# Output projection started head by head, and the down projection's activation loads moved to one DMA queue

### Which function is being tuned?

```python
def _L0_attn_ref(Q_input, Wq, Wk, Wv, Wo):          # Q_input (4, 4096, 2048) f32
    Q = (Q_input @ Wq).reshape(b, s, 16, 128)
    K = Q_input @ Wk
    V = Q_input @ Wv
    scores = jnp.einsum('bshd,btd->bhst', Q, K) * SCALE
    attn = jax.nn.softmax(scores, axis=-1)
    head_out = jnp.einsum('bhst,btd->bshd', attn, V)
    return head_out.reshape(b, s, 2048) @ Wo

def _L0_ffn_ref(x, w_gate, w_up, w_down):           # hidden size 8192
    gate = jnp.einsum('bsd,hd->bsh', x, w_gate)
    up = jnp.einsum('bsd,hd->bsh', x, w_up)
    return jnp.einsum('bsh,dh->bsd', jax.nn.silu(gate) * up, w_down)

x = _layernorm(x + _L0_attn_ref(x, Wq, Wk, Wv, Wo))
x = _layernorm(x + _L0_ffn_ref(x, w_gate, w_up, w_down))
```

### What was edited?

Two edits. In the output projection, the wait for all 16 heads ahead of the first matmul becomes one wait for each head, in the first accumulation group, and a full wait ahead of the second group. In the down projection, all loads of `gat_hbm` are issued from the sync queue, with the semaphores as they were; the scalar queue issues none.

```diff
-        r.w("tensor", "s_hoevac", (qc + 1) * 16)
         attrot = [stA[:, 0:256], stA[:, 512:768], stB[:, 0:256], stB[:, 512:768]]
...
+                first_grp = (dc == 0 and qt == 0)
                 for f in range(16):
+                    if first_grp:
+                        r.w("tensor", "s_hoevac", qc * 16 + f + 1)
                     r.do("tensor",
...
+                if dc == 0 and qt == 1:
+                    r.w("tensor", "s_hoevac", (qc + 1) * 16)
...
             par_g = gl % 2
-            gq = "sync" if par_g == 0 else "scalar"
             if gl < 2:
-                r.w(gq, "d_gw0", 16 * 8 * 16)
-                r.w(gq, "d_gw1", 16 * 8 * 16)
-                r.w(gq, "sD1_g", 32)
+                r.w("sync", "d_gw0", 16 * 8 * 16)
+                r.w("sync", "d_gw1", 16 * 8 * 16)
+                r.w("sync", "sD1_g", 32)
             else:
-                r.w(gq, "s_down", (pos_g - 1) * 2)
-            r.do(gq,
+                r.w("sync", "s_down", (pos_g - 1) * 2)
+            r.do("sync",
                  (lambda tc2=tc2, par_g=par_g: (lambda e: e.dma_start(
                      AP(RB, par_g * 16384,
```

### What does the profiler show before the change?

The page is one execution under the profiler, slowest core; times in us unless marked ns, Lnnn a source line. Parts: engine busy times, 40 slices in busy tenths (PEclk is TensorE's granted clock), DMA queues, the critical chain, the costliest instruction groups (busy, mean ns, idle before and its releaser), DMA issues.

```text
span 6495.6 us, 64999 instructions; the slowest of 8 cores (6465.8 to 6495.6 us)
## 1 busy us (share of the span) xinstructions
PE 4905.7 (76%) x27039; PEld 2517.7 (39%) x27328; DVE 710.9 (11%) x1027; ACT 1372.5 (21%) x1542; POOL 135.0 (2%) x255
## 2 busy tenths in 40 slices
PE   3999979979988996899998999994544544544523
PEld 3852242242242233344443444443434443443523
DVE  0211121121112111000000000000000000000011
ACT  0036636636636641000000000000000000000012
POOL 0000010010010000000000000000000000000000
PEclk9999989989999998999999999997777777777766
DMA  7110050050032015322223222225565556556564
GB/s 123 34 23 1 1 130 1 1 119 12 1 64 67 1 27 130 68 59 59 53 50 80 59 56 50 51 46 151 147 171 147 148 148 166 139 152 168 143 191 157
DMA packets 290287, 550.59 MB, mean 85 GB/s; under 512 B 48848, under 2 KB 145104, under 8 KB 270288
## 3 DMA queue, kind: packets, MB, share of 16 engines
q0 software_dynamic: 23984, 177.23, 15.0%
q1 hardware_dynamic: 160352, 186.71, 9.9%
q10 hardware_dynamic: 105664, 182.47, 9.9%
HBM read 608.21 MB, written 90.18 MB: 108 GB/s over the span
## 4 chain that ended last, share of the span: by engine, by line
PE 63%; DMA 23%; SPq 6%; ACT 2%; DVE 2%; issue 2%; another core or an unknown queue 1%; ACTq 1%; DVEq 0%; POOL 0%; POOLq 0%
DMA RB<-gat_hbm 15%; PE stB L672 10%; PE stA L663 9%; PE sr L431 8%; PE ho L423 7%; SPq L701 6%; PE ho L800 4%; PE sr L800 4%; PE stA L469 4%; PE stB L469 4%; DMA gat_hbm<-RE 3%; PE stA L800 2%; DMA RC<-wo_h 2%; PE stB L800 2%; DMA RC<-r_hbm 2%
## 5 line engine op out<-in xcount | busy, mean ns | idle before, releaser
L672 PE MATMUL stB<-RB,RC 128*128 128x512 bf16 x4015 | 925.7, 381 | 83.7 <-DVE RE L691 79.2
L663 PE MATMUL stA<-RB,RD 128*128 128x512 bf16 x4012 | 924.5, 381 | 49.3 <-ACT RE L682 30.8
L800 PE MATMUL ho<-RA,RB 128*128 128x256 bf16 x2816 | 334.8, 284 | 383.4 <-DMA RB<-gat_hbm 383.4
L672 PEld LDWEIGHTS stB<-RB,RC 128*128 128x128 bf16 x4096 | 400.0, 98 | 573.5 <-issue 100.5
L486 ACT ACTIVATE PTB<-stA 128x1024 bf16<-128x1024 f32 x512 | 524.7, 1025 | 408.0 <-PE stA L469 408.0
L431 PE MATMUL sr<-PTB,ONE 128*1 128x512 bf16 x2048 | 608.7, 378 | 0.0
L423 PE MATMUL ho<-PTB,RE 128*128 128x512 bf16 x1992 | 601.7, 381 | 4.2 <-issue 1.3
L663 PEld LDWEIGHTS stA<-RB,RD 128*128 128x128 bf16 x4096 | 399.4, 98 | 525.0 <-issue 51.9
L800 PE MATMUL sr<-RA,RB 128*128 128x256 bf16 x2688 | 317.1, 283 | 367.6 <-DMA RB<-gat_hbm 367.6
L486 ACT ACTIVATE PTB<-stB 128x1024 bf16<-128x1024 f32 x512 | 524.2, 1024 | 185.3 <-PE stB L469 185.2
L682 ACT ACTIVATE RE<-stA 128x512 f32<-128x512 f32 x256 | 152.8, 597 | 1697.9 <-PE stA L663 1397.1
(11 more groups left out here) (80 smaller groups left out, 2215.0 us busy)
## 6 DMA issues: line engine op xcount, KB each, us to landing
RC<-wo_h POOLq DMA_DIRECT2D x32, 1024.0 KB, 10.4
RD<-wg_h POOLq DMA_DIRECT2D x32, 1024.0 KB, 8.0
RC<-wu_h POOLq DMA_DIRECT2D x32, 1024.0 KB, 13.6
gat_hbm<-RE SPq DMA_DIRECT2D x256, 128.0 KB, 12.5
RA<-wd_h POOLq DMA_DIRECT2D x8, 4096.0 KB, 29.9
RC<-xt_h POOLq DMA_DIRECT2D x16, 1024.0 KB, 9.8
RA<-xn_h POOLq DMA_DIRECT2D x128, 128.0 KB, 5.2
y1f_hbm<-RA SPq DMA_DIRECT2D x16, 1024.0 KB, 9.3
```

Source lines behind the costliest of these rows:

```text
L663: (lambda i=i, j=j, g=g, tc=tc, gb_off=gb_off: (lambda e: e.matmul(stA[:, gb_off:gb_off + 512], wg_ap(g % 2, i * 256 + j * 128, i * 256 + ...
L672: (lambda i=i, j=j, g=g, tc=tc, gb_off=gb_off: (lambda e: e.matmul(stB[:, gb_off:gb_off + 512], wu_ap(g % 2, i * 256 + j * 128, i * 256 + ...
L800: (lambda e: e.matmul(db, gat_sb(par_g, ht * 256 + tsub * 128, ht * 256 + (tsub + 1) * 128), wd_sb(dc % 2, ht * 256, (ht + 1) * 256), star ...
```

### How long did it take before?

| what | us |
|---|---|
| time, median of 3 runs (6497.24 to 7240.59) | 6965.64 |
| the profiled execution's own time | 6497.24 |
| its span on core 0, the slowest (the cores: 6465.8 to 6495.6) | 6495.6 |
| TensorE busy, whole span | 4905.7 |
| TensorE busy, from 4396 us to the end (2,100 us, the down projection) | 966.19 |
| first matmul of the output projection (L514) held by the vector engine's product (L397), 4 times | 7.9 |

### What happened to the run time?

Change in run time: -9.1%.

The kernel became faster: the ratio to the kernel before is 0.9095, with a 95% interval of 0.9063 to 0.9127. The profiled execution took 5930.31 us, where the one of before took 6497.24 us.

The account below looks back on a forecast made before the run. The down projection was taken to become bound by the DMA engines: 1,213 us of transfer, 98 us for block changes and some 100 us for the last block, 1,410 us. Then 6,497 - 690 - 5, about 5,800 us, range 5,660 to 6,080.

Parts of the forecast that it names:

- The scalar queue's load stands behind the partial store: Down projection: the scalar queue's load is issued only when TensorE needs it, making two positions take some 62 us.
- A loaded position should last about 17 to 19 us; the stage becomes bound by the DMA engines: Down projection after the change: 17 to 19 us per loaded position, not 31; the stage takes 1,410 us, not 2,100.
- 14 us more at each block change: Down projection: at 7 block changes the reused buffer holds the next load back, 98 us in all.
- 1,213 us of transfer: Down projection: the stage's 329.44 MB at the pair's rate, 8.39 MB in 30.90 us.
- The matmuls of a position were priced at 14 us: Down projection before the change: two positions run from the two buffers at about 14 us each.
- The last column block: End of the down projection: some 100 us added for the layernorm chain, about 15 to 20 us a tile.
- The counter-case: Down projection: eight cores keep 153 GB/s, loads stretch, time stays about 6,490 us (within 2%: 0.04) or passes 6,600 (slower: 0.02).
- The head-by-head wait: Output projection: waiting for each head separately gives at most 7.9 us over four groups; 5 us counted.

### Why was the prediction right in its direction and 130 us too low?

**The main cause.** Each position of the down projection needs 4 MB of activations. Before, every second load was issued by the scalar engine, in whose program it stood behind a store that waits for the position just finished. So it went out only when TensorE already needed it, and 1.2 us behind the sync queue's load for the position after that. The lateness and the order both cost time, and runs took them apart with all loads on the sync queue. With every second load held back and issued second, the kernel took 6508.78 us, as long as before (6497.24 us). With the awaited load issued first, still late, it took 6227.06 us: 282 us for the order. With the loads issued on time, that is, with the change, it took 5930.31 us: 297 us for the lateness. The waits of TensorE for these loads went from 1,077.7 us through 790.2 us to 398.6 us.

**"The scalar queue's load stands behind the partial store": right, but half of the account.** The prediction named the late issue and noted that the pair of loads moves in 30.90 us, but treated the pair as one thing. The change puts the lateness right and, with it, the order, so the forecast did not need the difference. But once a load is late, the order within the pair was worth as much as the lateness: an awaited load issued first landed in 18.2 to 18.4 us, issued second in 31.7 to 31.9 us.

**The queue itself is worth little.** The late loads on one queue, in the old order, gave back the old time (1.002). And with both queues kept, but the scalar engine's load moved one position earlier in its program, the ratio was 0.921, close to the 0.9133 of the queue move alone. The Trainium skill, in "DMA: Bandwidth & Descriptors", section "Issuing engines are not separate DMA queues", says that transfers started by the scalar, sync or gpsimd engine run on the same 16 DMA engines and interleave. These runs agree: what counted was when, and behind what, a load was issued.

**"A loaded position should last about 17 to 19 us; the stage becomes bound by the DMA engines", with 14 us more at each block change: the step that was priced too low.** The stage took 1,535 us (from its first load at 4393.2 us to 5928.7 us) in place of 1,410 us. The bytes were sized well: 1,213 us of transfer was forecast, and the queues' shares from 4350 to 5930 us (53.5, 12.4, 9.1 and, for instructions, 0.3%) come to some 1,190 us. What was priced too low is the time in which the DMA engines are not busy. The prediction granted 14 us of it for each column block. A block now lasts some 177 us (the gpsimd engine's wait between two loads of the down weights), so at the engines' share of 0.80, over 1,000 us in the middle of the stage, they idle about 35 us in it. Over the 5.6 blocks of those 1,000 us that is 200 us in place of 79 us, 121 us more.

The loss lies in two places. An estimate from one block, 4911.57 to 5092.27 us: a pair of positions moves 9.44 MB (two loads of 4.19 MB, at the block change one of activations and one of weights, and 1.05 MB of residuals and partial results), which is 34.8 us at the 8.39 MB in 30.90 us that the prediction went by. Three pairs took 39.8, 38.8 and 36.2 us, 10 us more than three times 34.8 us. The two positions at the block change took 65.9 us, 17 us more than 34.8 and 14 us.

In the pairs, the cause is the loop of two buffers: load 22.67 us, matmuls 16.73 us, and the buffer is released only at the end, so two positions cost their sum, 39.4 us, and not the larger part. With each load split in two, the first half released half a matmul chain earlier, and TensorE starting on half a load, the DMA share rose from 0.80 to 0.94 and the time fell to 5717.34 us.

At the block change, TensorE waits 33.6 to 36.8 us. The awaited load took 49.98 us, with the load of 4 MB of down weights issued 0.4 us behind it, though these weights are needed only one column block later. And the awaited load itself goes out one position later than its buffer allows: the semaphore count waits for the last position of the block, but that half of RB was last read one position before, because the position after the change reuses the other half. The profile of the kernel before already had a load at a block change that took 46 us:

```profile
4919.52 46.12 DMA RB<-gat_hbm
```

That the weights and the late release make this wait is read from the trace and the program; no run moved either of them.

**The matmuls of a position were priced at 14 us, but cost 15.6 to 16.8 us behind a wait.** After TensorE had waited 9 us for a load, the granted clock was 0.84 over the next 16.5 us of matmuls, and 1.00 in the stretch after them. In a loop that adds load and matmuls, this counts in full.

**The last column block: right in kind.** The prediction added some 100 us for the layernorm chain through the scalar engine, and that chain now ends the kernel. The last matmul ended at 5829.5 us, 99 us before the end, where it ended 35 us before it in the kernel before. These 64 us, and 40 us in which TensorE waited there for the layernorm's additions, account for most of the 112 us by which 679 us less waiting for loads exceeds the 567 us of time.

**The counter-case, that eight cores hold one another to 153 GB/s, did not come.** The mean rate in the stage rose to 209 GB/s, and with each load split in two it was 258 GB/s over 1,000 us of it.

**The head-by-head wait: too small to see.** It was forecast at 5 us, at most 7.9 us, and the wait of 7.9 us is gone from the trace. With the queue move alone the ratio was 0.9133 (0.9111 to 0.9154), with both edits 0.9095 (0.9063 to 0.9127).

### What carries over to other kernels?

A prefetch is only as early as its place in the issuing engine's program: look for the waits that stand ahead of it there, not only for the wait that belongs to it. When two loads fall due together, issue the one that somebody waits for first. With two buffers, load and compute overlap only as far as the release of the buffer allows, so read the loop as a sum (load plus compute for two positions) before you call a stage bound by its transfers, and split the release if the DMA engines' share is below one. Where the loop changes block, look for a load that nobody needs yet and that falls due together with the awaited one; holding it back is the next thing to try here, and was not tried.

### What did the runs show of the hardware that was not expected?

Two 4 MB loads on one queue end one behind the other: with the awaited load issued first, it landed 18.2 us and the other one 32.4 us after its issue; with the awaited load issued second, the other one landed in 18.6 us and it in 31.7 us. On two queues, issued 1.2 us apart in the kernel before, they landed in 28.5 us and 30.9 us: both slow. The later of the two lands after 30.9 to 32.4 us either way, and a load alone took 17.05 us, so issuing the awaited load first costs the other one little.

Stretches of the kernel before in which TensorE waited, with a pair of loads in flight and with one alone:

```profile
5060.50:5090.50 30.00, 0.00 (x0) 0.00 (x0) 0.00 (x0) 0.00 (x0) 0.00 (x0) 0.54 1.04 288
...
5124.00:5140.00 16.00, 0.00 (x0) 0.00 (x0) 0.00 (x0) 0.00 (x0) 0.00 (x0) 0.51 0.98 272
```

One load alone keeps the 16 DMA engines about as busy (0.98) as two (1.04). The granted clock in these idle stretches, 0.54 and 0.51, is close to the lower of TensorE's two levels, 1.2 GHz.
